# A two-layer graph network in one pass: order of copies in layer 0, bank of the scores in layer 2, and 22 dense steps placed in layer 1

## What was changed

Four things. In layer 0 the turned back rows of group s-1 are made and copied ahead of the source rows of group s, on TensorE and ScalarE (layer 2 had that order). In layer 2 the destinations' scores are written to a free part of bank 5 rather than over bank 0, so that transposes into bank 0 no longer wait for their copy; the waits that protect bank 5 from the dense steps are new. In a dense step's list on ScalarE the first square root stands ahead of a square of 384 elements. And the dense steps per edge step become 1 or 2 in layer 1 and none in layer 2, which makes the counts 53 / 13 / 37 / 2 / 0 / 32.

```diff
-DENSE = {0: lambda s: 3 if s < 12 else 1, "relations": 0, "between": (0, 13, 2), 1: lambda s: int(s % 2 == 0), 2: lambda s: int(s % 6 != 0)}
+DENSE = {0: lambda s: 3 if s < 12 else 1, "relations": 0, "between": (0, 13, 2), 1: lambda s: 1 + int(s % 3 == 0), 2: lambda s: 0}
 ITEMS = schedule()
+def first_products(s):
+    ks = [k for kind, l, i, steps in ITEMS for k in steps if (l, i) <= (2, s) and kind != "scores"]
+    return min(ks[-1] + 2, NSUB + 1)
+def scored(k):
+    l, s = next((l, s) for kind, l, s, steps in ITEMS if k in steps)
+    return 0 if l < 2 else min(max(s - 1, 0), NG[2]) if l == 2 else NG[2]
 # TensorE, dense(k), ahead of the first product
+if scored(k):
+    pe.wait_ge(scores_taken, scored(k))
 nc.tensor.matmul(BK[5][:, 0:n * D], M[0][:, :], xT[q % 3][:, 0:n * D], start=True, stop=True).then_inc(h1_made, 1)
 # TensorE, transposes(l, g)
-if l == 2 and g >= 3:
-    pe.wait_ge(scores_taken, g - 2)
 # TensorE, back(l, g)
 if l == 2:
-    pe.wait_ge(srcT_ready, FIRST[l] + min(g + 2, NG[l] - 1) + 1)
+    pe.wait_ge(hT_ready, first_products(g + 1))
     for t in range(w):
-        o = 2 * H * t
-        last = nc.tensor.matmul(BK[0][:, o:o + 2 * H], HT[n % 2][:, t * P:(t + 1) * P], A8[:, :],
+        o = SW + 2 * H * t
+        last = nc.tensor.matmul(BK[5][:, o:o + 2 * H], HT[n % 2][:, t * P:(t + 1) * P], A8[:, :],
 # TensorE, step
-if l == 2 and 0 <= s - 1 < NG[l]:
+if l != 1 and 0 <= s - 1 < NG[l]:
     back(l, s - 1)
 if 0 <= s < NG[l]:
     rows(l, s)
-if l != 2 and 0 <= s - 1 < NG[l]:
+if l == 1 and 0 <= s - 1 < NG[l]:
     back(l, s - 1)
 # ScalarE, dense(k): this block now stands behind the one with sd1 (Sqrt)
     nc.scalar.activation(p2[q % 2][:, 0:n * D], pT[q % 3][:, 0:n * D], ACT.Square).then_inc(p_squared, 1)
 # ScalarE, take_back: the scores are copied out of BK[5][:, SW:...]
 # ScalarE, step
-if l == 2 and 0 <= s - 1 < NG[l]:
+if l != 1 and 0 <= s - 1 < NG[l]:
     take_back(l, s - 1)
 if l != 1 and 0 <= s < NG[l]:
     take_rows(l, s)
-if l == 0 and 0 <= s - 1 < NG[l]:
-    take_back(l, s - 1)
```

More of the change, by code:

```diff
@@ L841, in dense @@
                     nc.scalar.activation(m2[q % 2][:, 0:n], mean, ACT.Square).then_inc(y_mean2, 1)
[L842 to L845, removed]
                 if (a := sub(k, -2)):
@@ L851, in dense @@
                     nc.scalar.activation(sd1[q % 2][:, 0:n], var1[q % 2][:, 0:n], ACT.Sqrt, bias=eps[:, 0:1]).then_inc(y_deviation, 1)
+                if (a := sub(k, -1)):
+                    q, y, n = a
+                    act.wait_ge(p_ready, q + 1)
+                    nc.scalar.activation(p2[q % 2][:, 0:n * D], pT[q % 3][:, 0:n * D], ACT.Square).then_inc(p_squared, 1)
                 if (a := sub(k, 2)):
@@ L927, in take_back @@
                     nc.scalar.copy(ADS.rearrange("p (h t) -> p t h", t=T)[:, t0:t0 + w, :],
-                                   cut(BK[0][:, 0:2 * H * w], 2 * H)).then_inc(scores_taken, 1)
+                                   cut(BK[5][:, SW:SW + 2 * H * w], 2 * H)).then_inc(scores_taken, 1)
                 nc.scalar.copy(ST[:, 0:c], BK[1][:, 0:c]).then_inc(back_taken, 1)
```

## The computation

```python
h = x @ W_emb + b_emb                                   # first network: two layers, B = 4 bases
for l in range(2):
    W = einsum('rb,bdf->rdf', w_coe[l], bases[l])
    agg = segment_sum(einsum('nd,rdf->rnf', h, W)[etype, src] * norm, dst)
    h = relu(batch_norm(agg + h @ self_loop[l]))
x = layernorm(x + h)
# second network: typed layer (8 types), then attention with 4 heads
h = sum_r mean_r(x[src], dst) @ W_r + x @ root + bias1
xl = h @ gat_w
alpha = softmax over dst of leaky_relu(a_src[src] + a_dst[dst])     # with a self loop
x = layernorm(x + segment_sum(xl[src] * alpha, dst) + gat_bias)
```

## Baseline

| | before |
|---|---|
| median of 3 runs | 1511.71 us (1510.47 to 1515.52) |
| the profiled execution's own time | 1521.09 us |
| its span | 1519.3 us |
| TensorE busy, in the span | 1225.4 us (81%) |
| VectorE busy | 975.3 us (64%) |
| GpSimd busy | 874.7 us (58%) |
| ScalarE busy | 727.0 us (48%) |
| dense steps in layer 0 / between 0 and 1 / layer 1 / between 1 and 2 / layer 2 / scores | 53 / 13 / 14 / 2 / 22 / 33 |

### One profiled run, no edit

One profiled execution on the slowest core, in us unless ns is written; L12 is line 12 of the kernel. 1 busy time (PEld: TensorE's weight loads), 2 busy tenths in 40 slices (PEclk: granted clock), 3 DMA queues, 4 the chain that ended last, 5 costly groups with the idle time before them and its releaser, 6 DMA issues. The chain is left out here.

```text
span 1519.3 us, 20397 instructions
## 1 busy us (share of the span) xinstructions
PE 1225.4 (81%) x5864; PEld 793.6 (52%) x5864; DVE 975.3 (64%) x2587; ACT 727.0 (48%) x2002; POOL 874.7 (58%) x805
## 2 busy tenths in 40 slices
PE   0578768998888988979896999999999878629770
PEld 0145545555545565545554565566665656418660
DVE  5756535555444567879896756666665589779760
ACT  0136555555444684656667343333433568713331
POOL 5777777677777478777502777200000477705775
PEclk9979989999999999999998999999999889759995
DMA  5465845566775536877873222221212233203321
GB/s 125 105 205 156 150 89 153 152 193 199 217 211 164 160 121 176 218 210 206 231 214 106 64 71 70 82 60 61 74 59 53 75 93 117 75 24 89 99 68 35
DMA packets 188204, 191.06 MB, mean 126 GB/s; under 512 B 27165, under 2 KB 149159, under 8 KB 187854
## 3 DMA queue, kind: packets, MB, share of 16 engines
q1 hardware_dynamic: 159398, 165.59, 38.4%
q0 software_dynamic: 25184, 21.18, 6.1%
q10 hardware_dynamic: 3512, 2.99, 0.9%
HBM read 141.98 MB, written 65.39 MB: 136 GB/s over the span
## 5 line engine op out<-in xcount | busy, mean ns | idle before, releaser
L512 POOL DMA_INDIRECT G<-l_d,slot_i x98 | 102.5, 1046 | 263.9 <-issue 263.9
L841 ACT ACTIVATE m<-BK 128x3 f32<-128x3 f32 x131 | 22.3, 171 | 379.0 <-PE BK L635 378.8
L706 PE MATMUL BK<-CBM,V 128*128 128x512 f32 (+1 forms) x400 | 185.8, 609 | 0.0
L698 PE MATMUL BK<-CBM,V 128*128 128x512 f32 (+1 forms) x400 | 172.3, 584 | 0.0
L1153 DVE TENSOR_TENSOR var<-BK,m 128x3 f32<-128x3 f32 x131 | 20.9, 159 | 231.9 <-ACT m L841 231.5
L512 POOL DMA_INDIRECT G<-y_d,slot_i x98 | 106.4, 1086 | 105.0 <-issue 105.0
L630 PEld LDWEIGHTS BK<-KC,pT 128*128 128x128 f32 x782 | 107.1, 199 | 111.7 <-issue 111.3
L1194 DVE TENSOR_TENSOR CBM<-CBM,EW 128x2048 f32<-128x2048 f32 (+1 forms) x50 | 112.3, 2248 | 79.1 <-ACT EW L899 66.6
L630 PE MATMUL BK<-KC,pT 128*128 128x129 f32 x782 | 118.2, 289 | 47.0 <-DVE Z L1171 46.7
L572 POOL DMA_INDIRECT out<-CBM,lead_i x98 | 99.3, 1013 | 81.8 <-ACT CBM L1002 52.3
L512 POOL DMA_INDIRECT G<-h_d,slot_i x98 | 116.5, 1189 | 44.2 <-issue 28.9
(11 more groups left out here) (305 smaller groups left out, 2689.5 us busy)
## 6 DMA issues: line engine op xcount, KB each, us to landing
CBM<-cb_d SPq DMA_DIRECT2D x48, 1024.0 KB, 7.5
XB<-in_x SPq DMA_DIRECT2D x130, 192.0 KB
out<-Z SPq DMA_DIRECT2D x130, 192.0 KB, 1.9
xs_d<-G SPq DMA_DIRECT2D x24, 256.0 KB, 7.4
hT_d<-EW SPq DMA_DIRECT2D x24, 256.0 KB, 2.3
h_d<-EW SPq DMA_DIRECT2D x24, 256.0 KB, 2.8
EW<-hT_d SPq DMA_DIRECT2D x24, 256.0 KB, 3.8
EW<-xs_d SPq DMA_DIRECT2D x24, 256.0 KB, 9.2
```

The costliest lines, as they stand in the source:

```text
L512: g_.indirect_dma_start(out=to[:, t, :], out_offset=None, in_=table, in_offset=bass.IndirectOffsetOnAxis(ap=idx[:, t:t + 1], axis=0), boun ...
L698: last = nc.tensor.matmul(u, V[2][:, r * D:(r + 1) * D], TYPED[q % 3][:, r % B * 512:r % B * 512 + c], start=False, stop=(r == R - 1))
L706: last = nc.tensor.matmul(u, V[l][:, b * D:(b + 1) * D], cb[:, b, :], start=False, stop=(b == B - 1))
```

## A guess before measuring

TensorE was taken to set the third layer's pace, with TensorE and VectorE both close to full in the second. Terms -74 + 57 - 10, root at nothing, summed to -27, so 1485 us, range 1465 to 1506 us.

## Measured

Change in run time: -1.3%.

The changed kernel takes 1493.88 us (median of 4, 1491.57 to 1496.09), where the kernel before took 1513.62 us beside it: a ratio of 0.9871, 95% interval 0.9842 to 0.9899. A second comparison on another chip gave 0.9826 (0.9781 to 0.987).

A forecast was written before the change was run, and what follows sets the result against it.

The forecast's parts named there:

- Leaving layer 2: Third layer: losing 22 dense steps of 2.9 us and the 10.2 us wait for the scores' copy saves about 74 us.
- Entering layer 1: Second layer: 23 more dense steps at 2.9 us each, 67 us, less about 10 of idle time: +57 us.
- Layer 0's order of copies: First layer: turned back rows copied first free their bank 0.6 us earlier; 10 of 23.3 us of transpose waits go.
- The root in front of the square: Dense step's ScalarE list: set at nothing, the square being already hidden behind VectorE's variance and ScalarE idling instead.
- The rival, two dense steps back to back at 4.5 us each: Second layer: recurrence through bank 7 binds, layer gains 103 us, time 1531 us; slower by over 0.3% had chance 0.09.

## Review

### Why the prediction was right, and where it was off

The forecast was 1485 us (-27); measured were 1493.88 us against 1513.62 (-19.7), inside the range, in part because two errors offset each other. The main cause of the gain is the placing of the dense steps. Done alone in the kernel before, it took the time to 1487.73 us, 0.98 of the time before (0.975 to 0.985): layer 2, where TensorE had been busy 97% of the time, fell from 343.8 to 270.4 us, and layer 1, where it had idled 24.4 us, grew only from 225.0 to 264.7. Everything else in the change together came to no gain on top of that, since one of its parts took back what another gave.

**Leaving layer 2, forecast -74 us: right.** Measured -72.9. The sum was 22 steps of 2.9 us and the 10.2 us wait for the scores' copy. Its reason was half wrong: it credited the wait's end to the scores' new bank. With the placing alone and the old bank the layer was just as short (270.4 us), so the wait goes with the dense steps and needs no bank. With the new bank, the copy order and the root but the old placing the layer took 349.2 us: the transposes then waited 11.7 us for the next copy in ScalarE's list, and the scores' products 5.2 us for a dense step's copy out of the bank that they now share. Whether the bank would have returned the wait with the square left ahead of the root was not run.

**Entering layer 1, forecast +57 us: close, by two errors that offset each other.** Measured +51.0. The forecast charged 2.9 us a step and took off 10 us of idle time. With the placing alone the layer grew by 39.7 us only, with 20 of the 23 steps (22 from layer 2, one from the scores) in the stretch so measured: 2.0 us for each. TensorE's busy time grew by 52.5 us (253.10 - 200.58) and its idle time fell by 12.8, from 24.4 to 11.6; and the busy time grew less than 20 times 2.9 us while the granted clock of the layer rose from 0.97 to 1.00. With the other parts, of which only the root reaches layer 1, it grew by 11.3 us more (264.7 to 276.0); with the square put back ahead of the root it was 264.6 again.

**Layer 0's order of copies, forecast -10 us: right by itself, and hidden.** In the changed kernel layer 0 gained 2.1 us in one profile and 7.9 in another. With the square put back ahead of the root it took 403.8 us, 11.6 less than the placing alone (415.4), which has the old order; with the root in front and the old order it took 424.8. TensorE's idle time in the layer, which scatters less than the length, says the same: 56.1 us with the old order and 45.7 with the new one where the square is first, 65.4 and 54.4 where the root is.

**The root in front of the square, forecast nothing: wrong, and this is the step that failed.** In a dense step ScalarE squares 384 elements and takes a square root for which VectorE first makes the variance; the change put the root ahead. The forecast saw that the square was hidden behind VectorE's variance and that ScalarE would idle instead, and charged nothing for it. But the pause now stands in front of a square that was ready, and delays everything behind it in ScalarE's list. In a one-step group of layer 0 the second root came 0.36 us later after the step's start (1.95 against 1.59 us) and VectorE's scan 0.34 us later, while the first root itself came only 0.08 us earlier. TensorE waits for what comes of that scan: in layer 1 for the scan itself, 15.7 us with the root in front and 2.2 with the square, in layer 0 for the copy of the rows made from its sums, 17.5 and 14.1. With the square put back the changed kernel took 1479.47 us, 0.973 of the time before against 0.9871 and 0.9826 with the root in front. By these ratios the root cost 15 to 21 us of some 1514; the chips differ and each ratio has some 0.003 to 0.005 to either side, so the stages are the firmer evidence. Layer 1 accounts for 11.3 of it; there VectorE waited 14.4 us in 32 waits for the second root, and never with the square first. Layer 0 accounts for 6.5 to 12.3 us by its length and for about 9 by TensorE's idle time (45.7 us with the square first, 54.4 and 54.9 with the root). Alone, in the kernel before, the root made the time 1.0292 of what it was. The Trainium skill says the same of the queue: ScalarE's and VectorE's instructions are strict FIFO ("TensorE: Matmul & The Clock Gate", section "Architectural detail: the array is 16× 32×32, not 1× 128×128"). The trace agrees: with the root first ScalarE idles 0.23 us in front of it and only then squares, and with the square first the square starts 0.07 us after the step's first operation, without a wait.

**The rival, two dense steps back to back at 4.5 us each: did not come.** A dense step's first product waits until VectorE has read the one before (its tile is Z), and the rival said that this would bind and that layer 1 would gain 103 us. TensorE waited 7.1 us in all for it there. Only nine groups hold two steps; one such group took 13.47 us from the start of its products with the bases to that of the next group's, the groups with one step on either side of it 10.55 and 11.04, so the second step cost about 2.7 us.

So the sum -74 + 57 - 10 + 0 should have read, by the stages, about -73 + 40 - 10 + 20 = -23, the last term the root's cost in layers 0 and 1: the 0 there was the largest error, and the term of layer 1, too large by 17, covered most of it. That the forecast came within 8 us of the measured gain is luck to that extent. The other parts of the run, after layer 2, kept their length as forecast, since the gathers of l_d there take 128 to 131 us and the scatter 127 to 128 in either kernel.

### What to carry to other kernels

Filler work belongs where the engine that it needs has idle time, and the idle time that it fills there is to be taken off its duration: with the placing alone changed, 20 steps gave back 3.7 us each where TensorE was full, the wait that each brought along included (343.8 to 270.4 us), and 20 cost 2.0 us each where it idled (225.0 to 264.7 us). Before an operation that waits is moved ahead of one that is ready, in a list that an engine works in order, look at what stands behind both: here 0.08 us were won on the operation moved and 0.35 lost on all that followed. A wait that ends with a copy need not be ended by another buffer, if the next copy in the same list is waited for as well and the new buffer needs a wait of its own: here 10.2 us became 11.7 and 5.2. First look at what keeps the copying engine busy.

### What the hardware showed that was not expected

TensorE's clock fell behind some pauses of under 1 us. In layer 2 of the kernel before, pauses of 0.54 us behind a run of small products left the granted clock at 1.00 (2.4 GHz) over the whole stretch. In the one profile with the root alone moved, pauses of 0.87 us stand at the same place and the granted clock was 0.97 over the stretch. Behind six of these 19 pauses a product of 1.02 us took 1.9; behind the one that ends at 1023.11 us the granted clock was 0.50, the lower of the two levels (1.2 GHz), from 1024 to 1026 us, and 1.00 again from 1027. TensorE's row for these two us, the granted clock behind the count:

```profile
1024.00:1026.00 2.00, 2.00 (x6) 0.50 0.54 153
```

Behind the other thirteen the same product took 1.02. The cost was 10 us of busy time, more than the 7 us that the idle time grew by. The length of the pause alone does not decide it: in layer 1 of the changed kernel TensorE paused 0.8 to 1.5 us for the scan in many groups, as in this one, and the granted clock was 1.00 throughout:

```profile
700.47 1.13 PE L700 MATMUL BK<-EW,M 128*128 128x512 f32 x2 [1.29 <-DVE EW L1240]
```

What else decides it was not shown. With the old placing layer 1's granted clock was 0.97 or 0.98 in three profiles, with the new placing 1.00 in five; that the dense steps between the pauses are the reason was not tested by itself. The Trainium skill describes, for another kernel, in bf16, TensorE's clock moving between its two levels where the engine idles briefly and often between groups of products ("TensorE: Matmul & The Clock Gate", section "A second HAM failure mode: psum-queue depth-cycling"). The layer at 0.97 with pauses under 1 us agrees with that; layer 1 at 1.00 with pauses as short shows that such pauses need not do it.
